# The last image pair of a deformable sampling loop in code of its own

### What is the reference?

```
# layer 0, per image
attn = softmax(scale * qn @ kn.T + 16 * sigmoid(bias))     # 8 heads, 1024 x 1024
out  = proj(attn @ v);  x = x + out;  x = x + experts(LN(x))
# layer 1, per image, channels in groups; side 3, 5, 7
for conv in (3x3, 5x5, 7x7):
    offsets = conv2d(u, off_w)             # 2 * taps values per pixel
    patch   = bilinear(u, grid + offsets)  # 4 corners per tap and pixel
    u       = u with sum(patch * weight) in the next channels
x = x + (u @ w5 + b5) * LN(x)
```

### What does the change do?

The loop runs seven turns. The eighth pair is sampled in straight code behind the loop on each engine, in which the calls that do layer 0 work (`before`) and those that prepare a pair after it are absent. Waits that named the next pair name the last one instead. The diff, cut to its core:

```diff
+        closing = IMAGE_PAIRS - 1
 # GpSimd: the body becomes sample(pair)
-            with gp.Fori(0, IMAGE_PAIRS) as pair:
+            with gp.Fori(0, closing) as pair:
+                sample(pair)
+            sample(closing)
 # SyncE
-            with sp.Fori(0, IMAGE_PAIRS) as pair:
+            with sp.Fori(0, closing) as pair:
 ...
+            stage_image(1, closing)
+            for p in range(1, len(visits)):
+                write_table(p, closing)
+            hold_image(0, closing)
+            keep_image(0, closing)
+            hold_image(1, closing)
+            keep_image(1, closing)
-            sp.wait_ge(*visits[0].table_ready.now(IMAGE_PAIRS))
-            sp.wait_ge(*stored.now(B + 1))
+            sp.wait_ge(*visits[-1].table_ready.now(closing))
+            sp.wait_ge(*stored.now(B - 1))
 # TensorE, behind its loop over closing turns
+            for slot in range(slots):
+                p, v, u = place_in_pair(slot)
+                if u == 0 and p == len(visits) - 1:
+                    finish(0, closing)
+                if p < len(visits) - 1:
+                    if u == 0:
+                        turn_image(p + 1, closing)
+                    convolve(p + 1, closing, v.conv.products_at(u, visits[p + 1].conv))
+                    if u == v.conv.turn_at:
+                        turn_offsets(p + 1, closing)
+            finish(1, closing)
 # ScalarE likewise, with place_image, copy_offsets and finish
 # VectorE, behind its loop
+            step = Chain(closing_steps, dve)
+            here = [0] * BUFFERS
+            for slot in range(slots):
+                p, v, u = place_in_pair(slot)
+                if u == 0 and p == len(visits) - 1:
+                    finish(step, 0, closing)
+                here[slot % BUFFERS] += 16 * sizes[slot]
+                combine(step, v, closing, u, slot, here[slot % BUFFERS])
+                if u == v.conv.prepare_at and p < len(visits) - 1:
+                    prepare(step, p + 1, closing)
+            finish(step, 1, closing)
+            step.end()
```

More of the change, by code:

```diff
@@ L1009, in attention_to_deformable @@
         opening_steps = k.counter("def_opening_steps", PREPARE_STEPS)
-        steps = k.counter("def_steps", sum(
-            PREPARE_STEPS + 4 * len(v.conv.units) + (TILES if len(v.conv.pieces) > 1 else 0) for v in visits) + 2)
+        own_steps = sum(
+            PREPARE_STEPS + 4 * len(v.conv.units) + (TILES if len(v.conv.pieces) > 1 else 0) for v in visits) + 2
+        steps = k.counter("def_steps", own_steps)
+        closing_steps = k.counter("def_closing_steps", own_steps - PREPARE_STEPS)
+        closing = IMAGE_PAIRS - 1
         zeroed = k.counter("def_zeroed")
@@ L1113, in visit_before @@
                 return visits[p - 1], pair
-            return visits[-1], None if isinstance(pair, int) else pair - 1
+            return visits[-1], None if isinstance(pair, int) and pair == 0 else pair - 1
         block = ctx.enter_context(nc.Block())
@@ L1119, in _, with sample @@
         def _(gp):
-            with gp.Fori(0, IMAGE_PAIRS) as pair:
+            def sample(pair):
                 for n in range(slots):
@@ L1478, in finish @@
                 pe.wait_ge(*visits[4 + which].doubled.now(pair))
-                pe.wait_ge(*(visits[0].positions_taken.now(pair + 1) if which
-                             else visits[-1].positions_taken.now(pair)))
+                if which and isinstance(pair, int) and pair == closing:
+                    pe.wait_ge(*added[0].now(pair))
+                else:
+                    pe.wait_ge(*(visits[0].positions_taken.now(pair + 1) if which
+                                 else visits[-1].positions_taken.now(pair)))
                 k.settle(pe)
@@ L1505, in _ @@
             turn_offsets(0, 0)
-            with pe.Fori(0, IMAGE_PAIRS) as pair:
+            with pe.Fori(0, closing) as pair:
                 for slot in range(slots):
@@ L1648, in _ @@
             copy_offsets(0, 0)
-            with act.Fori(0, IMAGE_PAIRS) as pair:
+            with act.Fori(0, closing) as pair:
                 for slot in range(slots):
@@ L1661, in _ @@
                 finish(1, pair)
+            for slot in range(slots):
+                p, v, u = place_in_pair(slot)
+                if u == 0 and p == len(visits) - 1:
+                    finish(0, closing)
+                if p < len(visits) - 1:
+                    if u == 0:
+                        place_image(p + 1, closing)
+                    if u == v.conv.turn_at:
+                        act.wait_ge(*combined.now(closing, v.base + 1))
+                        copy_offsets(p + 1, closing)
+            finish(1, closing)
         @block.vector
@@ L1853, in _ @@
             opening_steps.open_with(dve)
+            closing_steps.open_with(dve)
             added[0].counter.open_with(dve)
@@ L1862, in _ @@
             opening.end()
-            with dve.Fori(0, IMAGE_PAIRS) as pair:
+            with dve.Fori(0, closing) as pair:
                 step = Chain(steps, dve, pair)
```

### What does the profiler show before the change?

One profiled execution on the slowest core, in us unless ns is written; L12 is line 12 of the kernel. 1 busy time (PEld: TensorE's weight loads), 2 busy tenths in 40 slices (PEclk: granted clock), 3 DMA queues, 4 the chain that ended last, 5 costly groups with the idle time before them and its releaser, 6 DMA issues. The chain is left out here.

```text
span 17592.9 us, 166541 instructions
## 1 busy us (share of the span) xinstructions
PE 12489.2 (71%) x49944; PEld 6646.6 (38%) x49944; DVE 11838.6 (67%) x14835; ACT 4787.2 (27%) x7474; POOL 10379.0 (59%) x10841
## 2 busy tenths in 40 slices
PE   7876666676666667666666766666667665899987
PEld 4433333333333333333343334333433342455542
DVE  2245775677567756775677577657765777899975
ACT  4422222222222222222222222222222223222235
POOL 0047777777777777777777777777777774000012
PEclk9877777777777777767777777777777777999988
DMA  1012332233223322332232223223322331000000
GB/s 44 20 37 70 89 90 61 70 90 89 60 71 93 85 57 74 95 82 59 77 91 75 63 78 96 70 65 81 96 64 66 86 95 47 5 1 1 1 6 17
DMA packets 792070, 1106.92 MB, mean 63 GB/s; under 512 B 479968, under 2 KB 587713, under 8 KB 790285
## 3 DMA queue, kind: packets, MB, share of 16 engines
q0 software_dynamic: 440320, 864.71, 18.5%
q1 hardware_dynamic: 350824, 231.19, 5.8%
HBM read 1048.17 MB, written 49.00 MB: 62 GB/s over the span
## 5 line engine op out<-in xcount | busy, mean ns | idle before, releaser
L1828 DVE TENSOR_TENSOR def_patches<-def_patches,def_sums_ps 128x1344 f32<-128x1344 f32 (+3 forms) x1408 | 1975.3, 1403 | 2742.2 <-DMA def_patches<-def1b_table,def_index 762.7
L1133 POOL DMA_INDIRECT def_patches<-def2a_table,def_index x3136 | 2990.0, 953 | 1050.5 <-issue 938.8
L1133 POOL DMA_INDIRECT def_patches<-def2b_table,def_index x3136 | 2974.0, 948 | 1012.3 <-issue 934.9
L1294 PE MATMUL pre_ps<-pre_work,attn_value 128*32 128x128 f32 x18432 | 3191.2, 331 | 0.0
L1830 DVE TENSOR_REDUCE def_sums_ps<-def_patches 128x336 f32<-128x1344 f32 (+3 forms) x1408 | 3093.4, 2197 | 48.6
L1271 PE MATMUL pre_ps<-attn_turned 64*128 64x512 bf16 x2304 | 848.4, 455 | 2349.7 <-DVE attn_low L1735 2161.9
L1294 PEld LDWEIGHTS pre_ps<-pre_work,attn_value 128*32 128x32 f32 x18432 | 2233.7, 132 | 748.1 <-issue 550.3
L1284 PE MATMUL pre_ps<-ident,pre_work 128*128 128x128 f32 x9216 | 1988.5, 353 | 635.8 <-ACT pre_work L1550 607.5
L1550 ACT ACTIVATE pre_work<-pre_logits,attn_low 128x1024 f32<-128x1024 f32 x1152 | 1320.2, 1146 | 3834.7 <-DVE attn_low L1735 3834.4
L1557 ACT ACTIVATE pre_work<-pre_ps 128x512 f32<-128x512 f32 x2304 | 1375.6, 597 | 3219.2 <-PE pre_ps L1284 3216.4
L1735 DVE CUSTOM_DVE_ANT_0 pre_logits<-pre_ps,attn_bias 128x1024 f32<-128x1024 f32 x1152 | 1410.6, 1224 | 905.8 <-PE pre_ps L1271 416.2
(11 more groups left out here) (339 smaller groups left out, 13568.4 us busy)
## 6 DMA issues: line engine op xcount, KB each, us to landing
attn_bias<-bias_windows SPq DMA_DIRECT2D x576, 240.0 KB
def_patches<-def2a_table,def_index POOLq DMA_INDIRECT x3136
def_patches<-def2b_table,def_index POOLq DMA_INDIRECT x3136
def_patches<-def1a_table,def_index POOLq DMA_INDIRECT x1600
def_patches<-def1b_table,def_index POOLq DMA_INDIRECT x1600
def_patches<-def0a_table,def_index POOLq DMA_INDIRECT x576
def_patches<-def0b_table,def_index POOLq DMA_INDIRECT x576
def_stage<-mid_normed SPq DMA_DIRECT2D x34, 256.0 KB, 4.5
```

Source lines behind the costliest of these rows:

```text
L1133: nc.gpsimd.indirect_dma_start(patches[:, n % BUFFERS, (t - first) * s.patch:(t - first + 1) * s.patch], None, v.table[:], bass.IndirectOf ...
L1294: last = nc.tensor.matmul(back[lane:lane + LANE, t * P:t * P + P], value[:, at, h, :], probs_t[:, i % 2, at * P:at * P + P], start=(at == ...
L1828: step.then(v_.tensor_tensor(corners, corners, over(shares, one), ALU.mult))
```

### How long did it take before?

| | before |
|---|---|
| time, median of 3 runs (lowest to highest) | 17621.06 us (17616.02 to 17632.3) |
| profiled execution: its time, its span | 17594.72 us, 17592.9 us |
| busy share PE, DVE, ACT, POOL | 71%, 67%, 27%, 59% |
| instructions executed | 166541 |
| instruction queues q8 + q14 | 6.86 + 4.15 MB |
| indirect gathers by table 2a, 2b, 1a, 1b, 0a, 0b | 3136, 3136, 1600, 1600, 576, 576 |
| mean granted TensorE clock | 0.785 of full speed |

### What was expected?

GpSimd's serially issued gathers were taken to bound the sampling loop; 44 us of buffer waits plus a few microseconds of outliers and extra issue made about 48 us, taken as 17621 - 50 = 17571 us, range 17548 to 17594 (8 in 10).

### Faster or slower?

About level: a run takes 0.33% less time than it did.

| | before | after |
|---|---|---|
| time, median of 8 runs each (lowest to highest) | 17619.18 us (17611.26 to 17632.3) | 17559.76 us (17548.24 to 17581.03) |
| ratio, 95% interval | | 0.9967 [0.9956, 0.9978] |
| profiled execution: time, span | 17594.72, 17592.9 us | 17558.93, 17557.2 us |
| instructions executed | 166541 | 154107 |
| last pair, first gather to last gather (starts) | 12974.9 to 14678.55: 1703.7 us | 12978.2 to 14640.67: 1662.5 us |

The change saves 59 us by the medians of this comparison, and 43.5 us in the last pair by the two traces. Both figures compare the same two programs; the experiments come back to the difference.

What follows compares the result with a forecast made beforehand.

Steps and rivals of the forecast that it cites:

- The gathers bound the pair: Sampling loop, last pair: 1328 gathers issued one after another, 1.25 us start to start, 1660 us; they stay at that pace.
- The waits for buffers go: Last pair: GpSimd's waits for VectorE to free a patch buffer, 23.3 + 20.2 us, vanish, saving 44 us.
- long gathers: Last pair: outlier gathers and extra issue go too, saving a few microseconds, about 48 us together with the buffer waits.
- layer 0's last slot: End of the last pair, 25 us from last gather's start to last addition: attention's last slot leaves it, perhaps 3 us.
- TensorE at its lower clock: End of the last pair: TensorE, mostly idle, may do last transposes and products at lower clock, giving back the perhaps 3 us.
- Straight code costs GpSimd nothing: Last pair's code past the loop: no more fetching than the loop, which at 66 bytes per instruction is fetched anew each turn.
- the way to the other side: GpSimd's straight code past the loop issues 0.06 us slower at each of 1328 gathers, 80 us; time about 17653 us.

Runs made afterwards that it cites:

- second comparison: The changed kernel once more, unedited and with more rounds, against the kernel before: 17564.46 us against 17611.28 us, ratio 0.9975 [0.9966, 0.9984].

### Why was the prediction right, and which terms missed?

The prediction was 17571 us (17548 to 17594), 50 us less than before; measured were 17559.76 us, 59 us less, and in a second comparison with more runs 47 us less. The main cause of the measured outcome is that GpSimd, whose gathers set the pace of sampling, no longer stands still while VectorE is held by layer 0 work with all four patch buffers full. That is 38.6 of the 43.5 us by which the last pair got shorter in the traces.

- *The gathers bound the pair, and taking layer 0 away leaves them as they are.* Right. The median gather is 946 ns with 0.30 us of issue, before and after. TensorE, ScalarE and VectorE lost 916, 395 and 264 us of work in a stretch that lost 41 us.
- *The waits for buffers go, 44 us.* Right in kind, too large in size. All waits that the trace ascribed to VectorE went from 45.0 to 0.3 us, but each of these 21 waits held the 0.30 us of issue that any gather has. What went is the difference of the gaps between gathers, 442.95 against 404.34 us, or 38.6 us, nearly all of it in three waits of 23.0, 12.4 and 4.2 us.
- *A few microseconds of long gathers go as well.* Right: 2.6 us. Gathers longer than 0.96 us fell from 26 to 14.
- *At the end, layer 0's last slot leaves some 3 us, and TensorE at its lower clock gives them back.* The first half held, 2.2 us. The second did not: the last products go two in every 0.61 us in both traces, as the granted clock was 0.50 there before as well (0.50 of full speed, the lower level). Over the whole last pair it fell from 0.76 to 0.55 once attention was gone, and GpSimd waited no longer for it: 0.30 us before each gather.
- *Straight code costs GpSimd nothing.* Right, and the way to the other side did not come: issue is 404.3 us over 1327 gathers after, 398.2 us over 1307 before, 0.305 us each. The instruction queues carried 10.15 MB for 154107 instructions, 66 bytes each as before. With the straight code kept and the layer 0 work put back beside it, the kernel took 17596.55 us against 17602.78 us, ratio 0.9997 [0.9988, 1.0007]: the gain hangs on the work that left, not on the form of the code.

That the cost lay in holding VectorE for long pieces, and not in how busy it was, was tried on the changed kernel. 38 multiplies at the start of the last pair, 8 ahead of its first unit and 30 in one piece behind it, brought back a single wait of 21.7 us and lengthened the pair by 22.4 us. 220 multiplies spread over its units, 268 us of work, left it at 1686.0 us (1686.4 without them), provided that one of their inputs lay in PSUM. With both inputs in SBUF they lengthened it by 62 us, in the gathers themselves and not in waits.

What missed are sizes: the waits (44 for 38.6 us), the clock at the end, which took nothing back of the 2.2 us, and some 2 us in the sum that no term names, as the terms add up to about 48 and the forecast takes off 50. The traces show 43.5. The first comparison's 59 us is more than the traces account for; that 50 lies between the two measured differences, 47 and 59, is in part luck. The first comparison's interval, 0.9956 to 0.9978, reaches down to 39 us; the second's is 0.9966 to 0.9984. Between profiles the seven loop turns, whose code the change leaves alone, vary by up to 30 us. That the remaining 16 us are such variation was not shown run by run, and a gain of a few microseconds in the loop is not excluded.

### What carries over to other kernels?

In this kernel, work on other engines cost the bound engine only what made it wait or lengthened its own instructions. Before pricing the removal of a large piece of work, add up the bound engine's idle time in that stretch and subtract the gap that it has anyway before every instruction. Here 1575 us of work on three engines were worth 43 us. With N buffers, look at the longest time for which the consumer is held, and at how full the buffers are when it begins, not at its busy share: a hold of 37 us cost 23 us here though four buffers last 45 us, since the consumer had begun 35 us behind the first gather.

### What did the runs show of the hardware?

A VectorE multiply with both inputs in SBUF (128x1024 f32, 1.22 us) lengthened the gathers that GpSimd began while it ran: 220 of them, spread over the last pair, added 62 us to the durations of the gathers, 0.28 us each, with single gathers up to 1.97 us instead of 0.95. Of the 220 gathers that began inside such a multiply, 163 were longer than 0.96 us, and every one of these ended 0.81 to 0.83 us after the multiply did; the others had begun in its last 0.14 us. A gather that already ran when a multiply began was not lengthened by it. With one input in PSUM the same number added nothing. The Trainium skill, "SBUF — State Buffer", section "Who interferes with whom", says that a VectorE instruction with two SBUF inputs contends with a GpSimd instruction that reads SBUF, since its second input comes through a read interface that the two share. These two runs agree with it for indirect gathers, 62 us against none. The kernel's own multiply, whose shares are copied to PSUM ahead of it, runs beside gathers of 0.95 us.

The changed kernel's 14 gathers longer than 0.96 us show the same: each began while VectorE ran an instruction on SBUF alone, ten of them with two inputs and four with one (two casts and two of tensor_scalar), and twelve ended 0.81 to 0.82 us after that instruction, two 0.70 us after it. The longest, in the preparation of a visit:

```profile
13625.83 0.98 DVE L1836 TENSOR_TENSOR def_cells<-def_cells 128x784 f32<-128x784 f32 x1
13625.90 1.72 POOL L1136 DMA_INDIRECT def_patches<-def1b_table,def_index  x1 [0.30 <-issue]
```
